# Another order in the first block: a hidden group amid the first tile, other squares on VectorE, later marks

### What does this kernel compute?

```python
def reference(x, adj, W_proj, b_proj, W_gcn, b_gcn):      # x 8192x128, adj 8192x8192
    sim = tanh(adj * adj)
    filt = sim * (adj > 0)
    vals, idx = top_k(filt, 350)                           # per row
    new_adj = zeros.at[rows, idx].set(where(keep, vals, 0))
    h2 = tanh(x @ W_proj + b_proj)
    feat = relu(new_adj @ (h2 @ W_gcn) + b_gcn)
    return layernorm(x + feat)
```

### What was edited?

In the first tile the product of hidden group 1 moves from ahead of the tile to behind its chunk 1, its load behind that of chunk 1, and its bias and tanh from behind half (2,1) to behind half (3,0). Three small matmuls instead of one stand behind the product of group 0. In the first block VectorE squares tiles 7 and 11 in place of 8, 11 and 13; the marks and additions of pairs 5, 7, 9 and 11 come one tile later, and hidden groups 14 and 15 are finished behind tile 11 instead of 10. In the other blocks VectorE squares tile 2 in place of 1. In the tail the projection of the second piece comes one chunk earlier.

```diff
-FIRST_DVE_SQUARES = (0, 1, 2, 5, 8, 11, 13)
-DVE_SQUARES = (0, 1, 4, 8, 12)
+FIRST_DVE_SQUARES = (0, 1, 2, 5, 7, 11)
+DVE_SQUARES = (0, 2, 4, 8, 12)
...
-WARM_UP = (6, 1)
+WARM_UP = (6, 3)
...
-        HIDDEN_FIRST = (0, 1)
+        HIDDEN_FIRST = (0,)
...
-        FINISHED_BEHIND = {1: (2, 1), 4: (5, 1), 5: (6, 2), 7: (8, 2), 8: (10, 2), 9: (12, 2), 10: (14, 2)}
+        FINISHED_BEHIND = {1: (2, 1), 4: (5, 1), 5: (6, 2), 7: (8, 2), 8: (10, 2), 9: (12, 2), 11: (14, 2)}
...
-        AMID_HALVES = {(0, 0): 0, (2, 1): 1}
+        AMID_HALVES = {(0, 0): 0, (3, 0): 1}
...
-        FIRST_MARK = {3: 1, 4: 3, 7: 5, 9: 7, 11: 9, 13: 11, 15: 13}
-        FIRST_ADD = {5: 3, 7: 5, 9: 7, 11: 9, 13: 11, 15: 13}
+        FIRST_MARK = {3: 1, 4: 3, 8: 5, 10: 7, 12: 9, 14: 11, 15: 13}
+        FIRST_ADD = {5: 3, 8: 5, 10: 7, 12: 9, 14: 11, 15: 13}
...
-            load_xT(1)
             for c in range(1, TC):
                 load_chunk(0, c)
+                if c == 1:
+                    load_xT(1)
...
                     if c == TC - 1:
                         last.then_inc(bank_product, 1)
+                    if first and t == 0 and (c, a) == (1, BANKS - 1):
+                        hidden(1)
...
-                            if (n, t - NT + PIECEWISE, c) in ((1, 0, 2), (2, 1, 0)):
+                            if (n, t - NT + PIECEWISE, c) in ((1, 0, 2), (2, 0, 3)):
                                 project_piece(n - 1)
```

### Where does the old version spend its time?

The page is one execution under the profiler, slowest core; times in us unless marked ns, Lnnn a source line. Parts: engine busy times, 40 slices in busy tenths (PEclk is TensorE's granted clock), DMA queues, the critical chain, the costliest instruction groups (busy, mean ns, idle before and its releaser), DMA issues.

```text
span 924.4 us, 6368 instructions
## 1 busy us (share of the span) xinstructions
PE 913.8 (99%) x2458; PEld 433.6 (47%) x2458; DVE 850.4 (92%) x459; ACT 811.2 (88%) x340; POOL 186.8 (20%) x84
## 2 busy tenths in 40 slices
PE   8999999999999999999999999999999999999997
PEld 4554444444444444444444444444444444455545
DVE  6889999999999999999999899979999899997974
ACT  5989779989898999989799799997989889896981
POOL 0000000073000900046000640007300091001901
PEclk9999999999999999999999999999999999999999
DMA  9999978889887898878988789887988879887500
GB/s 343 404 425 430 374 300 344 333 302 340 308 320 284 311 330 325 296 276 335 333 296 319 282 316 330 318 288 281 338 325 302 319 283 332 317 306 278 199 23 25
DMA packets 40897, 281.73 MB, mean 305 GB/s; under 512 B 2976, under 2 KB 19616, under 8 KB 25376
## 3 DMA queue, kind: packets, MB, share of 16 engines
q1 hardware_dynamic: 32368, 276.77, 80.2%
q10 hardware_dynamic: 8496, 4.52, 1.6%
HBM read 277.09 MB, written 4.19 MB: 304 GB/s over the span
## 4 chain that ended last, share of the span: by engine, by line
PE 87%; SPq 4%; DVE 4%; DMA 2%; issue 2%; ACT 1%; POOL 0%; POOLq 0%; DVEq 0%
PE accT L827 74%; PE accT L836 10%; SPq L279 2%; DMA ring<-adj_tiles 2%; SPq L276 1%; DVE pair_mark L567 1%; PE turned L870 1%; PE last_acc L836 1%; DVE ring L518 1%; DVE ring L548 1%; DVE hid L513 1%; ACT ring L411 0%; ACT ring L415 0%; DVE marks L574 0%; PE turned L888 0%
## 5 line engine op out<-in xcount | busy, mean ns | idle before, releaser
L827 PE MATMUL accT<-ring,hid 128*128 128x512 f32 x1792 | 772.5, 592 | 2.1 <-ACT ring L415 1.3
L827 PEld LDWEIGHTS accT<-ring,hid 128*128 128x128 f32 x1792 | 339.0, 190 | 424.1 <-issue 420.7
L415 ACT ACTIVATE ring<-ring 128x4096 f32<-128x4096 f32 x121 | 434.0, 3615 | 4.9 <-DVE ring L518 2.3
L411 ACT ACTIVATE ring<-ring 128x4096 f32<-128x4096 f32 x83 | 299.7, 3611 | 71.5 <-DVE ring L548 68.8
L567 DVE SCALAR_TENSOR_TENSOR pair_mark<-ring 128x4096 bf16<-128x4096 f32 x60 | 265.2, 4419 | 27.3 <-issue 20.9
L518 DVE SCALAR_TENSOR_TENSOR ring<-ring 128x4096 f32<-128x4096 f32 (+2 forms) x58 | 187.0, 3242 | 8.3 <-DMA ring<-adj_tiles 7.9
L548 DVE TENSOR_SCALAR ring<-ring 128x4096 f32<-128x4096 f32 x83 | 187.2, 2285 | 2.5 <-DMA ring<-adj_tiles 2.5
L266 POOL TENSOR_TENSOR neg_mean<-moments,pool_const 128x8 f32<-128x8 f32 x7 | 15.1, 2155 | 691.8 <-DVE moments L615 691.8
L574 DVE TENSOR_TENSOR marks<-marks,pair_mark 128x4096 bf16<-128x4096 bf16 x60 | 137.5, 2292 | 2.0
L836 PE MATMUL accT<-ring,hid 128*128 128x512 f32 (+1 forms) x256 | 104.2, 540 | 0.0
L836 PEld LDWEIGHTS accT<-ring,hid 128*128 128x128 f32 x256 | 45.0, 191 | 35.5 <-issue 31.3
(11 more groups left out here) (66 smaller groups left out, 208.8 us busy)
## 6 DMA issues: line engine op xcount, KB each, us to landing
ring<-adj_tiles SPq DMA_DIRECT2D x121, 2048.0 KB, 7.7
ring<-adj_tiles SPq DMA_DIRECT2D x27, 512.0 KB, 13.5
x_sb<-x SPq DMA_DIRECT2D x8, 512.0 KB, 9.0
hid<-xT_tiles SPq DMA_DIRECT2D x15, 256.0 KB, 13.7
out<-norm_sb ACTq DMA_DIRECT2D x7, 512.0 KB, 8.8
ring<-adj_tiles SPq DMA_DIRECT2D x2, 256.0 KB, 3.8
hid<-xT_tiles ACTq DMA_DIRECT2D x1, 256.0 KB, 3.4
out<-norm_sb ACTq DMA_DIRECT2D x1, 256.0 KB, 2.3
```

The source lines that it names most:

```text
L411: nc.scalar.activation(ring[:, t % R, :, :], ring[:, t % R, :, :], ACT.Square).then_inc(act_squared, 1)
L415: nc.scalar.activation(ring[:, t % R, :, :], ring[:, t % R, :, :], ACT.Tanh).then_inc(filtered, 1)
L827: last = nc.tensor.matmul(accT[:, parity, a, :], hid[:, t, c * D:(c + 1) * D], ring[:, t % R, c, a * BANK:(a + 1) * BANK], start=(t == 0 a ...
```

### How fast was the old version?

| | |
|---|---|
| median of 3 runs | 926.74 us (925.82 to 927.77) |
| profiled execution: own time, span | 926.27 us, 924.4 us |
| busy PE / DVE / ACT | 913.8 (99%) / 850.4 (92%) / 811.2 (88%) us |
| L827, matmuls of the big product, x1792 | 772.5 us |
| L518, clip and square on DVE, one 128x4096 tile | 4.42 us |
| L548, clip alone on DVE | 2.29 us |
| L411, square on ACT; L415, tanh on ACT | 3.61 us; 3.62 us |
| L567, mark of a pair; L574, its addition | 4.42 us; 2.29 us |
| L797, TensorE products of one hidden group in the first tiles | 1.05 us (16 for two groups: 1.95 us) |
| 10 to 20 us: PE, DMA | 9.19 us busy, 399 GB/s |
| 80 to 100 and 100 to 120 us: PE | 19.02 and 19.64 us busy |
| 120 to 900 us: PE | busy throughout |
| tail: projection of the second piece (L888) | starts at 913.92 us, 0.83 us |

### Did it help?

The kernel needs nearly the same time, 0.21% less.

The changed kernel took 924.87 us (median of 12 runs, 924.22 to 925.44) against 926.68 us (12 runs, 925.82 to 928.14): ratio 0.9979, 95% interval 0.9971 to 0.9987, or 1.8 us less, with 1.2 to 2.7 us in the interval. Timed once more later, the same kernel took 925.69 us against 926.83: ratio 0.9986, interval 0.9977 to 0.9995. The ratios are estimated from all runs and differ a little from the quotients of the medians.

The account below looks back on a forecast made before the run. TensorE was taken to bound the kernel, busy for 913.8 of 924.4 us. First tile +0.3 and first block -1.3 gave -1.0 us on 926.74, so 925.8 us, range 924.7 to 927.0.

Parts of the forecast that it names:

- what the first block gives back: Middle of the first block: the waits of 0.97 us at 91.6 and 0.36 us at 105.9 go, net -1.3 us.
- Its reason: First block: ScalarE runs late; tile 7 squared by VectorE spares it 3.6 us ahead of tile 10.
- something that frees slots later: First block: marks made later free tiles 4 and 5 about 6 us later, still leaving the loads in time.
- Tile 10 ready at 90.2 us: First block: tile 10 ready near 90.2 us, when TensorE wants it at 90.6; tile 12 some 2 us early.
- The first tile: First tile: chunk 1 about 0.65 us earlier, but group 1's products behind it cost about 0.95 us; net +0.3 us.
- Later blocks and tail: Later blocks: square moved where TensorE never waits, 0; tail: projection moved by one chunk, 0 to -0.1 us.
- The strongest way to the other side: VectorE holds back tile 8 or 9, TensorE waits 1 us at two or three tiles; about 928.9 us; slower by over 0.2%: 0.06.

### Why was the prediction right, and where its steps were off?

**Direction and size.** 925.8 us was forecast, within 924.7 to 927.0; 924.87 and, timed once more, 925.69 us were measured. That is 1.8 us less (1.2 to 2.7) and 1.1 us less (0.5 to 2.1) than before, where the sum of the prediction had 1.0. The first value lies only 0.17 us inside the range, and a gain of over 0.2%, as its ratio of 0.9979 just is, had been given a chance of 0.14. Two terms were off in the same direction, as told below: what the first block gives back was put too low, and the first tile was charged 0.3 us that did not show.

**The main cause, predicted.** The gain comes from the first block's new order of squares and marks: VectorE now clips tiles 10 and 12 ahead of the marks of the pairs before them, and ScalarE has these tiles ready sooner for TensorE. Put into the kernel before by itself, that order took 925.05 us against 926.31 (ratio 0.9989, 0.9980 to 0.9998), while the first tile's part by itself took 926.73 against 926.31 (1.0001, 0.9992 to 1.0009), and the later blocks and the tail by themselves 926.23 (0.9996, 0.9988 to 1.0005). At an equal landing of tile 7, TensorE starts tile 10 1.11 us earlier (34.08 us behind it instead of 35.19) and the stop at tile 12 is gone.

**The size of that step, too small.** The prediction took 1.3 us, the idle time the profile shows at tiles 10 and 12. Counted from the starts of the tiles, the stops had cost 1.15 and 0.62 us; the new order gives back 1.11 + 0.62 = 1.73 us where TensorE comes in time to wait. Where it comes late, it gave back almost nothing: in the two such executions seen, in which TensorE reached tile 8 at 79.7 to 79.9 us instead of 76.7, it took 840.06 us from there to the last projection with the old order and 839.92 us with the new. The Trainium skill says in "Perfetto Trace Analysis", section "Tensor Engine Instruction (MATMUL, LD_WEIGHTS)", that the end of a matmul is computed by the profiler and not observed. This trace agrees: one and the same stop is 0.62 us by the starts of the matmuls and 0.36 us by the printed idle time, which counts from a computed end.

**Its reason, not borne out.** The prediction put the waits down to ScalarE running late, and the gain to the 3.6 us that the square of tile 7 on VectorE spares ScalarE ahead of tile 10. But the square of tile 8 comes to ScalarE in exchange: ahead of tile 10's tanh it squared tiles 7, 9 and 10 before and squares 8, 9 and 10 after, so nothing is spared there. ScalarE had been waiting for VectorE: 0.66 us for the clip of tile 10 and 2.60 us for the clip of tile 12, which stood behind the marks of pairs 7 and 9. With the marks one tile later these waits are gone. From ScalarE's start on tile 9 to its start on tile 10 it was 8.86 us before and 8.12 after, 0.74 of the 1.11 us; the other 0.36 us lie between VectorE's start on tile 7 and ScalarE's on tile 9 (18.92 and 18.56 us). That the forecast of tile 10 at 90.2 us came close is thus no proof of the reason given for it.

**Why it takes both moves.** With the marks moved and the squares left, ScalarE's stretch from tile 9 to tile 10 is the same 8.12 us and the stop at tile 12 is gone, but VectorE's square of tile 8 stands ahead of the moved marks, ScalarE waits 4.08 us for the clip of tile 9, and the kernel took 928.07 us against 926.73. With the squares moved and the marks left it took 929.18 us: VectorE did square, mark and addition (11.1 us) ahead of the clip of tile 8, and ScalarE waited 5.43 us for it. Only together do the moved marks stand behind tiles that VectorE merely clips (8, 10, 12, 14). The prediction named the marks only as something that frees slots later. That part held: the loads behind pair 5 were issued 6.8 us later (71.01 instead of 64.24 us), and VectorE waited for no load from tile 9 to tile 13.

**Tile 10 ready at 90.2 us, missed in the profiled execution.** It was ready at 90.9 us and TensorE still waited 0.87 us. In this execution tile 7 landed 0.52 us later than in the one before (56.93 and 56.41 us), and VectorE waited for tile 8 until 63.18 us. In three executions with the new order, tile 10 started 27.83 to 27.86 us after tile 8 landed, so it hangs on the loads; in a fourth TensorE came too late to wait for it. With the first block's order alone tile 8 landed at 62.40 us and tile 10 started at 90.24, as forecast.

**The first tile, a term that did not show.** The prediction charged 0.3 us: the chunk of the first tile that waits (chunk 1) 0.65 us sooner, but 0.95 us of products of hidden group 1 behind it. It left out that TensorE had also stood still for 1.41 us for the x^T of group 1. In the profiled pair chunk 1 came 1.39 us sooner and tile 1 started 0.49 us earlier. Over all profiled executions chunk 1 landed at 8.91 to 10.44 us in the old order (six) and 8.11 to 9.93 in the new (four), so two single profiles do not measure the order. More important, wherever TensorE waits at tile 10, what it gains before that tile, or loses up to the length of the wait, changes only the wait, since tile 10 then hangs on the loads, VectorE and ScalarE. Whether the part earns something when a start is very late stays open: the full change took 925.69 us with it and 926.32 without it, against 926.83 of the kernel before, with intervals of the ratio of 0.9977 to 0.9995 and 0.9981 to 1.0000.

**Later blocks and tail, right.** The prediction put both at nothing to 0.1 us. No wait of TensorE was there to be removed. In the tail the projection of the second piece comes 0.22 us sooner relative to its neighbours and the last projection not at all.

**The strongest way to the other side** was that the moved marks hold back tiles 8 or 9 on VectorE, so that ScalarE stays late and TensorE waits. With the squares moved too, ScalarE waits 1.43 us for the clip of tile 9, but TensorE waits at neither tile. With the squares left it did happen: with the marks moved alone TensorE waited at tiles 9 and 10, and the kernel was 1.3 us slower.

### What carries over to other kernels?

When three engines hand each other tiles, follow the late tile back to the last thing that came from outside, here the landing of tile 8; only changes to the chain between that and the wait count, and a head start upstream of it is absorbed, as long as the engine at the end still waits there. Before calling an engine late, look at what it waited for: here ScalarE stood behind VectorE's marks. Price a stop of TensorE by the distance between starts over a stretch of known work, not by the idle time printed. Moving a long operation between two engines and moving the work queued behind it may each lose and together win, so test the pair as well as the parts.

### What did the runs show of the hardware?

In three executions a longer stop of TensorE in the first tile went with a low clock. After 2.87 us of waiting for the x^T of group 1 the granted clock was 0.50 (1.2 GHz of the 2.4) from 8 to 14 us, and tile 4 started 3.2 us later than in the kernel before (45.29 us against 42.12), of which 1.3 us were there when the product of group 1 began (8.52 us against 7.22); after a stop of 3.27 us for the same x^T it was 0.50 from 10 to 14 us; after a stop of 2.22 us ahead of chunk 1 it was 0.50 from 12 to 14 us; in the profiled runs of the kernel before and of the changed one it stayed at 1.00, with stops of 1.41 and 1.26 us, and so it did in another with a stop of 1.68 us. The Trainium skill, "TensorE: Matmul & The Clock Gate", section "HAM oscillation — how this bites in real kernels", describes matmul bursts that start at the cold clock after a wait for a DMA. The traces with the stops for x^T agree: the products that ended the 2.87 us stop began at 8.52 us, in the stretch at 0.50. With the 2.22 us stop the matmuls began at 11.33 us in a stretch with a mean of 0.91, and 0.50 followed.

The landing of the same early load differs by over 1 us between executions, in either order of the loads: VectorE began chunk 1 at 8.91 to 10.44 us in the old order and at 8.11 to 9.93 in the new. Single profiles of two kernels can differ by that much with no cause in the kernels.
